# Dealing 1024 inner units in runs of 128 instead of with stride 8, in a fused four-layer kernel

**Trace summary.** The page is one execution under the profiler, slowest core; times in us unless marked ns, Lnnn a source line. Parts: engine busy times, 40 slices in busy tenths (PEclk is TensorE's granted clock), DMA queues, the critical chain, the costliest instruction groups (busy, mean ns, idle before and its releaser), DMA issues.

```text
span 451.5 us, 6306 instructions
## 1 busy us (share of the span) xinstructions
PE 398.9 (88%) x2122; PEld 201.3 (45%) x2122; DVE 318.8 (71%) x651; ACT 195.1 (43%) x295; POOL 160.7 (36%) x175
## 2 busy tenths in 40 slices
PE   0048559899999999999999999999999999999993
PEld 0014234434554446544654465445554465446442
DVE  6787989986769666975688577767697569753521
ACT  0193416353443464345445345544434644453311
POOL 3375921374005630365016700661056303400402
PEclk9986959899999999999999999999999999999998
DMA  7840100031003110221004100411031102200101
GB/s 192 242 143 18 35 1 1 1 110 47 1 2 116 39 48 0 62 90 52 0 0 151 41 12 0 139 28 36 0 116 39 48 0 56 95 1 0 48 0 46
DMA packets 17299, 23.22 MB, mean 51 GB/s; under 512 B 10056, under 2 KB 12360, under 8 KB 17160
## 3 DMA queue, kind: packets, MB, share of 16 engines
q0 software_dynamic: 6688, 18.10, 12.9%
q1 hardware_dynamic: 1816, 3.54, 2.2%
q10 hardware_dynamic: 8784, 1.44, 1.9%
HBM read 18.88 MB, written 4.19 MB: 51 GB/s over the span
## 4 chain that ended last, share of the span: by engine, by line
PE 67%; DVE 18%; issue 5%; ACTq 4%; ACT 2%; DVEq 1%; POOL 1%
PE bank L394 19%; PE bank L396 19%; PE bank L395 19%; PE bank L538 3%; PE bank L492 3%; DVE diag L736 2%; ACTq L593 2%; DVE hf L862 2%; PE bank L494 2%; DVE hs L722 2%; DVE bgu_blk L723 2%; PE bank L477 1%; DVE diag L722 1%; DVE x2f L782 1%; DVE wgu L723 1%
## 5 line engine op out<-in xcount | busy, mean ns | idle before, releaser
L394 PE MATMUL bank<-x2s,wgu 128*128 128x512 f16 x256 | 97.4, 380 | 2.3 <-DVE hf L862 2.0
L396 PE MATMUL bank<-x2s,wgu 128*128 128x512 f16 x256 | 97.3, 380 | 0.0
L395 PE MATMUL bank<-x2s,wgu 128*128 128x512 f16 x256 | 97.3, 380 | 0.0
L663 ACT ACTIVATE silu<-bank 128x512 f32<-128x512 f32 x64 | 38.1, 595 | 114.5 <-PE bank L492 114.4
L862 DVE SCALAR_TENSOR_TENSOR hf<-bank,silu 128x512 f32<-128x512 f32 x64 | 44.1, 690 | 42.2 <-ACT silu L663 31.9
L366 POOL COPY rows_b_blk<-rows_b 128x1 uint32 (+1 forms) x7 | 3.9, 551 | 148.9 <-issue 148.9
L338 POOL DMA_INDIRECT out_x<-y,rows_out x31 | 31.3, 1009 | 57.4 <-ACT y L585 43.9
L394 PE MATMUL bank<-hs,wdd 128*128 128x512 f16 x128 | 48.6, 380 | 1.1 <-DVE x2f L782 0.9
L395 PE MATMUL bank<-hs,wdd 128*128 128x512 f16 x128 | 48.5, 379 | 0.0
L396 PE MATMUL bank<-hs,wdd 128*128 128x512 f16 x128 | 48.5, 379 | 0.0
L585 ACT ACTIVATE hs<-hf 128x512 f16<-128x512 f32 x64 | 39.9, 624 | 15.0 <-DVE hf L862 14.4
(11 more groups left out here) (200 smaller groups left out, 718.6 us busy)
## 6 DMA issues: line engine op xcount, KB each, us to landing
wgu_raw<-in_L_cond_Wg SPq DMA_DIRECT2D x2, 512.0 KB, 7.0
wgu_raw<-in_L_cond_Wu SPq DMA_DIRECT2D x2, 512.0 KB, 10.9
wd_raw<-in_L_cond_Wd SPq DMA_DIRECT2D x1, 1024.0 KB, 12.7
ad_raw<-in_L_cond_Ad ACTq DMA_DIRECT2D x1, 512.0 KB, 17.5
out_x<-y,rows_out POOLq DMA_INDIRECT x31, 2.4
got<-in_L_cond_weights,rows_blk POOLq DMA_INDIRECT x28, 2.4
x<-in_x,rows_blk POOLq DMA_INDIRECT x28, 2.8
y<-in_L_cond_W ACTq DMA_DIRECT2D x1, 256.0 KB, 5.4
```

What stands on the lines that cost most here:

```text
L394: nc.tensor.matmul(ps, whi, vhi, start=start, stop=False)
L395: nc.tensor.matmul(ps, wlo, vhi, start=False, stop=False)
L396: return nc.tensor.matmul(ps, whi, vlo, start=False, stop=stop)
L663: nc.scalar.activation(silu[:, m % 2], gate_ps[m % 2][:], ACT.Silu, scale=INV).then_inc(silu_done, 1)
```

**Timings so far.**

| | us |
|---|---|
| device time, three runs | 452.86, 451.23, 452.77 (median 452.77) |
| span of the profiled execution | 451.5 |
| busy: PE / DVE / ACT / POOL | 398.9 / 318.8 / 195.1 / 160.7 |
| longest waits of PE, all before 61 us | 10.3 on `deal` (DVE), 10.0 on `zu` (DVE), 8.4 on `agu` (DVE), 6.7 on `x0s` (DVE) |
| ad_raw (512 KB, one issue), issue to landing | 17.5 |
| wd_raw (1024 KB, one issue), issue to landing | 12.7 |
| DMA engines' busy share, 8 to 16 us | 1.01 |

**Computes.**

```python
x = x + einsum('bct,bcd->bdt', x, w0[i0])                      # 200 matrices 32x32
x = x + einsum('bct,bcd->bdt', x, w1[i1]) + bias[i1][:, :, None] # 8 matrices 32x32
gate = x @ Wg + (x @ Ag[i1]) @ Bg[i1]                          # 256 -> 1024, rank 16, 8 adapters
up   = x @ Wu + (x @ Au[i1]) @ Bu[i1]
h    = silu(gate) * up
x = x + h @ Wd + (h @ Ad[i1]) @ Bd[i1]                         # 1024 -> 256
x = x + x @ W3.T + ((x @ A3[i3].T) @ B3[i3].T) * scal[i3]      # 256 -> 256
```

**Patch.** The view of the down weights, of A down, and of the columns of gate, up and B change from "unit = 8p + m" to "unit = 128m + p". With it the down weights arrive in runs of 1 KB (8 KB before), A down in runs of 64 bytes (512 bytes before) and in eight transfers instead of one, and the splits read contiguous columns instead of every eighth.

```diff
-    wd_v = wd.rearrange("(p m) n -> p m n", m=MF)
-    ad_v = ad.rearrange("n (p m) r -> p n (m r)", m=MF)
+    wd_v = wd.rearrange("(m p) n -> p m n", m=MF)
+    ad_v = ad.rearrange("n (m p) r -> n p m r", m=MF)
...
         def cols(ap):
-            return ap.rearrange("p (c m) -> p m c", m=MF)
+            return ap.rearrange("p (m c) -> p m c", m=MF)
...
-        W_LOADED = {"agu": 16 * 2 * KT, "wgu0": 32, "wgu1": 32, "ad": 16, "wd": 16}
+        W_LOADED = {"agu": 16 * 2 * KT, "wgu0": 32, "wgu1": 32, "ad": 16 * NAD, "wd": 16}
...
-            act.dma_start(ad_raw[:].rearrange("p n m r -> p n (m r)"), ad_v).then_inc(s_w["ad"], 16)
+            for n in range(NAD):
+                act.dma_start(ad_raw[:, n], ad_v[n]).then_inc(s_w["ad"], 16)
```

**Outcome.** New time over old: 0.9889, so faster.

The changed kernel takes 447.49 us (median of 4 runs, 447.31 to 447.83) against 452.81 us (median of 4, 451.23 to 454.03): the ratio is 0.9889, 95% interval 0.9865 to 0.9913, so 5.3 us less. Forecast were 450.5 us; the time lies in the stated range, but the gain is 2.3 times the forecast one. The profiled execution (447.31 us) has a span of 445.2 us, 6.3 us less than the one of before. That is 1.0 us more than the medians differ by; what follows divides the 6.3 us of this pair of traces.

A forecast was written before the change was run, and what follows sets the result against it. The prediction took TensorE as busy from about 62 us on, so only the start counted: +5.5 (later start) - 3.3 (collision missed) - 2.5 - 2 (low parts) = -2.3 us, from 452.8 to 450.5 us, range 444 to 458.

The forecast's parts named there:

- From about 62 us on TensorE is busy without a break, and nothing that the change touches stands in its way: Kernel after about 62 us: no gain expected there; the change is decided in the first 62 us.
- off the path: From about 62 us on: shorter ScalarE and VectorE work on the picked B was claimed not to affect TensorE's time.
- The cost of A down in 64 byte runs: Start: 8192 packets of 64 bytes, where it was 1024 of 512, shift the start by 5.5 us.
- 7.0 us on 16 engines less what hides: ScalarE's queue: 7168 more packets at 15.6 ns of an engine each, part hidden under the large weight loads; 5.5 us taken.
- The collision with GpSimd's bias work: Start: VectorE's cast group of 4.48 us (1.12 us elsewhere), coming later, misses GpSimd's work; 3.3 us back.
- The low parts up to the first product with B: Before TensorE's first full block: shorter low parts of the weights and picked B give 2.5 us.
- behind it 2 us forecast: Behind TensorE's first full block: shrinking low parts give another 2 us.
- GpSimd's work moves along and keeps the collision: First block: most of the 7.85 us in B's low parts is waiting beside GpSimd's down-weight work, which shifts too.
- The strided reads: ScalarE's strided conversion costs 1.97 us per 1024 columns, contiguous 1.06; the four gate and up weights save 3.6 us.

**Why the prediction had the direction right and the size wrong.**

**The main cause.** The profiled span fell by 6.3 us, in two halves. One, 3.1 us, lies behind the first block's product with B. There, reading the picked B in contiguous columns took 0.44 us from each block (48.07 to 47.63 us from one to the next), 2.6 us over the six intervals from the second to the eighth; another 0.6 us lies between the first and the second and was not traced to a cause. With only the picked B's reads made contiguous in the kernel before, the block time was 47.65 us and the kernel 3.0 us faster by the ratio 0.9934 (0.9905 to 0.9963). With only A down's new load, or only the gate and up weights' new reads, the block time stayed at 48.03 and 48.08 us. TensorE's granted clock was 1.00 in these blocks before and after, so it is not the clock. The other half, 3.2 us, is the net of the start up to TensorE's first product with B: a later start (3.9 us lost) against shorter work and less waiting of VectorE beside GpSimd (7.1 us won). This half rests on the traces; no run has it alone.

**The step that failed: "From about 62 us on TensorE is busy without a break, and nothing that the change touches stands in its way".** The page of before shows a busy share near 9 tenths in every slice, but in six blocks TensorE waited up to 0.6 us at its first product with B (L492), 2.2 us in all, filed under "issue". This was a wait for VectorE's `zu`, the last split of the block's product with A: in the fourth block it ended at 209.39 us and the product began at 209.49 us. VectorE was late since it spent 2 x 2.0 us on the low parts of B ahead of the copies that end the down projection. I gave this work zero because it was "off the path"; its slack was short by 0.44 us per block, and the change cut VectorE's share by 2 x 0.78 us and ScalarE's by 2 x 1.01 us, either of which was enough: with only ScalarE's part contiguous the block time was 47.60 us, with only VectorE's 47.62 us. The gain ends there, because TensorE's own work then sets the block's time: it was busy for 287.3 of the 288 us from 112 to 400 us, against 285.1 before.

**The cost of A down in 64 byte runs: +5.5 us forecast for ScalarE, 5.16 us measured.** ScalarE's first computation moved from 21.11 to 26.27 us, and this delay came through to TensorE's first x0 product (the first layer's) as 3.9 us. With only this load changed in the kernel before, the kernel was 3.8 us slower by the ratio 1.0085 (1.0057 to 1.0114). The size came out, its working did not. It took the queue's packets for the price, 7.0 us on 16 engines less what hides; they took 0.8% of the span, 3.6 us. What held ScalarE was issuing: 17.88 us for the eight transfers where one had taken 1.54 us, less 11.2 us saved at the issues behind them (15.90 us before, 4.72 after). And the 5.16 us are one pair of traces: in four more kernels with the old loads ScalarE began between 19.17 and 21.77 us. In the changed kernel, putting A down's old load back gave 446.47 us, with an interval that overlaps the changed kernel's own: of 2.96 us won up to the end of `zu`, 2.2 were lost again in waits of the first block for VectorE (1.5 us for stage 3's weights in place of 0.8, and 1.5 for the low part of the down projection's input in place of none). So the 3.8 us hold for the kernel before; in the changed one the load costs less than these runs can tell.

The Trainium skill (DMA: Bandwidth & Descriptors, Specifications) gives 512 bytes as the least size for line rate, with a read-modify-write below it. The trace agrees in direction: 7280 more packets for the same bytes cost 0.8% of 16 engines' span of 445.2 us, 57 us of one engine's time. What part a read-modify-write has in it no run shows.

**The collision with GpSimd's bias work: 3.3 us forecast, 1.2 us measured net.** The group of casts for x0's matrices fell from 4.48 to 0.97 us as said, but VectorE's copies of A and of the w1 mask, which had been ahead of GpSimd's bias work before, now met it: 1.92 us instead of 0.33, 1.14 instead of 0.29. From the first low part of A to the low part of x0 VectorE needed 10.71 us, against 11.95 before. A collision was moved, not removed.

**The low parts up to the first product with B: 2.5 us forecast, 7.1 us measured; behind it 2 us forecast, none measured.** From the first x0 product to the end of `zu` took 25.06 us before and 17.97 us after. Of the 7.1 us, 1.3 came ahead of B's low parts, 2.0 in them (7.85 to 5.81 us) and 3.7 in the two small splits behind them (`zg`, `zu`). The forecast held that GpSimd's work moves along and keeps the collision. It moved along, but VectorE's low parts were done earlier in relation to it, and the small splits fell around the seam of GpSimd's two long operations on the down weights (56.93 to 57.02 us), where neither was held; before, `zg` had taken 4.38 us. With only VectorE's low part of B contiguous the same stretch took 18.72 us, with only ScalarE's high part 25.06 us. That is luck as much as saving, since it is a close race: after, `zu` and GpSimd's second operation start at the same 57.02 us; with B's high and low part contiguous and nothing else changed `zu` started at 53.72 us, GpSimd's at 53.71 us, and `zu` took 4.59 us. That kernel's times were spread from 446.4 to 451.8 us, those of the changed kernel only from 447.3 to 447.8 us. Whether the race makes the spread was not shown, and one thing speaks against it: in the traces a long wait for `zu` (8.1 to 10.0 us) goes with a mean granted clock of 0.969 to 0.973, a short one (3.5 to 4.2 us) with 0.980 to 0.983, and all ten runs of the spread kernel had 0.969 to 0.973, at 446.4 us as at 451.8. The 2 us behind it did not come since GpSimd's operation now ran beside the low parts of the weights (4.54 us, 4.03 before); with the gate and up weights alone contiguous, the same group took 2.49 us.

The Trainium skill (SBUF — State Buffer, Who interferes with whom) says that a VectorE instruction with two SBUF inputs contends with a GpSimd instruction that reads SBUF, that the shared port pair is an exclusive lock, and that the order of issue decides who blocks. In kind the traces agree: `zg` took 0.68 us alone and 4.38 us beside GpSimd, and ended 0.53 us behind it. In order they don't always: the first low part of B, recorded 0.36 us ahead of GpSimd's, was the one that took 5.84 us.

**The strided reads.** A block's low and high part of B, per 1024 columns, took 2.00 and 2.05 us with every eighth column and 1.22 and 1.04 us contiguously. This was sized rightly. The Trainium skill (SBUF — State Buffer, Door 1: The DMA port swizzle) speaks of 16 byte lines, with a penalty for each access that crosses into a new one; with one f32 in every 32 bytes each access crosses, and the times above agree in direction.

The sum as forecast (+5.5 - 3.3 - 2.5 - 2 = -2.3 us) lies near what the start alone gave (+5.16 - 1.24 - 7.09 = -3.17 us), but by luck, as misses offset each other; the 3.1 us behind the start are the term that was missing. That the time fell was forecast, but half of the fall came from blocks that were given nothing.

**What to carry to other kernels.**

A busy share of nine tenths does not say that the other engines' work is free. Look, in one block of a loop, at when the last operand of each product came, and whether the engine that made it ever waited for TensorE; 0.44 us lost in each of six blocks, and filed under "issue", is worth as much as a visible stall of 2.6 us. Before the layout of weights is changed, ask how often each matrix is read and by whom: the split of the picked B runs once per block, and one engine's contiguous read was enough to free TensorE. When two engines collide at a start, a shift can move the collision to another instruction, so don't book it as saved before a trace shows where it went. A length that hangs on such a race needs several traces before it is called a gain.

**What the runs showed of the hardware.**

- Eight transfers of 1024 packets of 64 bytes in one queue held the issuing engine for 17.88 us, and the next four (32 KB each) took 2.54 us; one transfer of 1024 packets of 512 bytes took 1.54 us to issue, and the next four were held for 10.89 us. Between queues, the weights of the other queue landed within 1 us of before (12.0 us against 12.7 for the down weights, despite 1 KB runs in place of 8 KB).
- A VectorE operation of 0.68 us took 3.9 to 4.6 us beside a GpSimd operation with 2048 columns, but one that begins within 0.01 us of GpSimd's can pass (at 57.02 us in the changed kernel, 0.68 us) or be held (4.59 us with only the picked B contiguous).
- A strided f32 read (one in 32 bytes) costs ScalarE 2.0 times and VectorE 1.6 times the contiguous one.
- TensorE's clock followed its idling at the start (1.00 is the 2.4 GHz level, 0.50 the 1.2 GHz one): from 54 to 60 us it did nothing before and was granted 0.62; after, with 2.54 us of work in the same stretch, 0.85, and from 60 to 66 us 0.53 and 0.87. It cost little: from the first block's `zu` to the second's it took 51.9 us before and 51.3 after. The two stretches are these, before and then after (length, busy time of PE, PEld, DVE, ACT, POOL, clock, DMA share, GB/s):

```profile
54.00:60.00 6.00, 0.00 (x0) 0.00 (x0) 5.97 (x2) 0.00 (x0) 5.60 (x1) 0.62 0.00 0
60.00:66.00 6.00, 5.04 (x17) 3.00 (x18) 4.61 (x7) 1.83 (x3) 0.00 (x0) 0.53 0.01 3
```

```profile
54.00:60.00 6.00, 2.54 (x11) 1.47 (x10) 4.79 (x5) 1.62 (x3) 5.92 (x2) 0.85 0.01 1
60.00:66.00 6.00, 6.00 (x28) 3.08 (x28) 6.00 (x7) 1.98 (x5) 1.64 (x1) 0.87 0.01 3
```
